# Two chunks of edge rows gathered later, and a histogram with 800 bins to a row, in a four-layer GNN kernel

## The chip, the cores and the metric

One core of one Trainium2 chip runs the whole program. The metric is the device time of one execution in microseconds (us). A core has five engines that run side by side: TensorE (PE), VectorE (DVE), ScalarE (ACT), GpSimd (POOL) and SyncE (SP). They wait for each other by semaphores. [...]

## The reference

Four graph layers run one after the other over 100000 nodes of 64 features and 50000 edges (src, dst; dst is sorted). Each layer normalises x, takes the positive part and adds its result to x:

```
# layer 0, two graph convolutions with self loops
deg = segment_sum(ones, d); dinv = rsqrt(deg)
agg = segment_sum((dinv[s] * dinv[d])[:, None] * x[s], d);  agg @ W.T + b
# layer 1, uses one row of edge_attr for each edge
msg = relu(x[src] + edge_attr);  agg = segment_sum(msg, dst)
out = relu(((1.0 + eps) * x + agg) @ W.T + b)
# layer 2, eight steps of attention
e = leaky_relu(s1[src] + s2[dst]);  a = edge_softmax(e, dst)
h = segment_sum(h[src] * a[:, None], dst);  th = th + h * temp[k + 1]
# layer 3, ten steps; it needs the out-degree of each node (how often it is a src)
m = (h * src_norm[:, None])[src];  h = segment_sum(m, dst) * dst_norm[:, None]
out = out + w[step + 1] * h
x = x + layer(relu(layernorm(x)))        # four times
```

## The kernel before, in words

**Layout.** The edges lie as 128 partitions times 392 columns ("seats"). The columns are cut into 28 chunks of 14. A node that receives no edge needs only dense arithmetic. Nodes are taken in 56 tiles of 1792 for that (the dense part). The others keep their row at a seat, in the tile X.

**Gathers.** GpSimd gathers rows of a table in DRAM by a list of indices, 128 rows with each instruction (`gather`, L483), so one chunk takes 14 instructions. The same engine scatters (`scatter`, L487). Both go through GpSimd's own DMA queue, in order.

**The preparation, up to about 3510 us.** GpSimd scatters each target's seat into `seatmap` (392 scatters). Beside that VectorE and TensorE count the out-degrees: for each of the 392 columns VectorE builds two one-hot tiles in f16, one of the source index's high part (L1320) and one of its low part (L1321, LOB = 1024 wide), and TensorE multiplies them into a table of NHI x LOB bins in PSUM (`count_nodes`). VectorE then does the first tiles of the dense part and waits for `map_loaded`, which SP signals when it has read the finished `seatmap`. After that GpSimd looks up the source of each edge and some chains of edges, gathers five chunks of edge rows (`attr_rows`), 392 columns of X, three more chunks by `attr_rows`, and 20 chunks by `edge_rows` (L622). An edge row is a row of `edge_attr` in the order of the seats. `edge_rows(c, s)` waits until the slot is free, copies 14 columns of indices and gathers 14 times into slot s: slot 0 is the tile `spare`, slot 1 is half of `G`. SP then stores the slot to `attr` in DRAM (`store_edges`). VectorE meanwhile ends the dense part and computes the first rows of table a (L1791 to L1798).

**The sweeps.** Sweep A gathers the 28 chunks of seats from tab_a, sweep B from tab_b, sweep C from tab_c. VectorE sums the gathered rows, and the layer's arithmetic gives the rows of the next table, which ACT stores. Only sweep C reads `attr` (its tile is `ea`, printed as shared). At the end of a sweep the sums that cross partitions are put right: GpSimd waits for the stored sums and gathers two small tiles (`front_sums`: tcar and FR), VectorE and TensorE compute one more row for each partition (`carry_in`, then `stage_b` or `stage_c` with R = 2), and GpSimd scatters it into the next table (`front_rows`). When that has landed, the next sweep begins. SP also waits for it before it loads the own rows of the next sweep.

**After sweep C** eight narrow sweeps (tables d) and ten narrower ones (tables e) follow, and the output is scattered. No line of the change is in these.

The order on each engine is the order of the program's text. No scheduler moves anything.

Of the kernel before, what the change touches and what calls it, by code (L numbers as in the profile page):

```python
# [3 lines left out]
def _build(nc, x, src, dst, edge_attr, W3, b3, W4, b4, W1, b1, eps, attn_w, temp, out):  # L4
# [30 lines left out]
    LOB = 1024  # L35
# [12 lines left out]
    with ctx:  # L48
# [177 lines left out]
        HI = HP[:, 0:2, :]  # L226
# [125 lines left out]
        EDGES = (NCH - MID) // 2  # L352
        assert MID + 2 * EDGES == NCH
# [7 lines left out]
        def _(sp):  # L361
# [61 lines left out]

            with sp.Fori(0, EDGES) as i:
                store_edges(2 * i + MID, 0)
                store_edges(2 * i + (MID + 1), 1)
# [11 lines left out]
            for k, t in (("a", tab_a), ("b", tab_b), ("c", tab_c)):  # L438
                if k == "c":
                    sp.wait_ge(attr_stored[0], 16 * MID)  # L440
                    sp.wait_ge(attr_stored[1], 16 * MID)
                    sp.wait_ge(edges_stored[0], 16 * EDGES)
                    sp.wait_ge(edges_stored[1], 16 * EDGES)
# [19 lines left out]
        def _(pool):  # L463
# [173 lines left out]
            with pool.Fori(1, EDGES) as i:  # L637
                edge_rows(2 * i + MID, 0)
                edge_rows(2 * i + (MID + 1), 1)
            for s in (0, 1):  # L640
                pool.wait_ge(edges_stored[s], 16 * EDGES)

# [71 lines left out]
            front_sums(raw, F_SEAT, F_TSEAT, D)  # L714
            front_rows(tab_b, F_TAB_W, rowsB[:, 0, :])
# [6 lines left out]
            front_sums(raw, F_SEAT, F_TSEAT, D)  # L722
            front_rows(tab_c, F_TAB_W, rowsC[:, 0, :])
# [305 lines left out]
        def _(pe):  # L1029
# [148 lines left out]
        def _(dve):  # L1178
# [134 lines left out]
            v.tensor_single_scalar(hi0, src0, LOB.bit_length() - 1, op=ALU.arith_shift_right)  # L1313
            v.tensor_single_scalar(lo0, src0, LOB - 1, op=ALU.bitwise_and).then_inc(dve_step, 1)
# [24 lines left out]
            v.tensor_scalar(lookN[0:NHI, :, 1], HI[0:NHI, :, :].rearrange("p a b -> p (a b)"), 1.0, None, ALU.max).then_inc(dve_step, 1)  # L1339
# [991 lines left out]
```

## Time and profile before

| what | us |
|---|---|
| median of 3 runs | 9275.63 (9274.99 to 9276.62) |
| the profiled execution, its own time | 9275.27 |
| span of the profiled execution | 9273.6 |
| POOL busy in the span | 6297.6 (68%) |
| DVE busy in the span | 5268.7 (57%) |
| PE busy in the span | 1598.9 (17%) |

The span runs from the first instruction to the last. The rest of the time (1.67 us) lies around it. Busy shares are means over stages in which different engines are late, so they do not say what an edit in one stage is worth. For that, the stretch of the edit has to be read by itself. An idle time is printed in brackets behind an instruction, with the event that ended it.

### The profile page before, as it was taken

Reading aid. Unit: us, or ns where it says so; the run is one execution under the profiler, and the core shown is the slowest. Engines: PE = TensorE matmul, PEld = TensorE weight load, DVE = VectorE, ACT = ScalarE, POOL = GpSimd, SP = SyncE. Lnnn points to the kernel's source line nnn. Section 1 sums busy time; section 2 is a strip of 40 time slices with the busy share of each in tenths; the row PEclk is TensorE's granted clock in tenths of the full one; section 3 lists DMA queues with packets and bytes.
Section 4 is the critical chain, followed back from the end, with each engine's and each line's share of the span. In section 5 each row is a group of like instructions: output and inputs, shape, how many; then the busy total and the mean of one; then the engine's idle time right before and its main releaser. Section 6 shows DMA issues by size and latency. Waiting matters only on the chain.

```text
span 9273.6 us, 59946 instructions
## 1 busy us (share of the span) xinstructions
PE 1598.9 (17%) x7434; PEld 1131.8 (12%) x7434; DVE 5268.7 (57%) x16349; ACT 581.8 (6%) x1205; POOL 6297.6 (68%) x6351
## 2 busy tenths in 40 slices
PE   5635231310355203530012200000000000000000
PEld 1124221210244202320012100000000000000000
DVE  6668464673888853446678777555548454333310
ACT  0012110100122101110000000000001000000000
POOL 6767766547777777767767577676556755677777
PEclk9855555555555555555555555555555555555555
DMA  0023111110344423333333322133322221433220
GB/s 11 4 78 108 59 61 34 66 40 0 89 134 129 120 84 82 95 82 91 91 97 113 84 46 49 42 46 42 37 30 72 48 45 41 43 42 40 35 27 19
DMA packets 604655, 568.99 MB, mean 61 GB/s; under 512 B 437740, under 2 KB 443809, under 8 KB 604496
## 3 DMA queue, kind: packets, MB, share of 16 engines
q0 software_dynamic: 189536, 151.31, 12.7%
q10 hardware_dynamic: 368192, 328.20, 10.7%
q1 hardware_dynamic: 46866, 88.94, 2.9%
q14 instruction: 56, 0.46, 0.0%
q8 instruction: 5, 0.08, 0.0%
HBM read 214.35 MB, written 357.06 MB: 62 GB/s over the span
## 4 chain that ended last, share of the span: by engine, by line
POOL 46%; issue 23%; DVE 18%; DMA 10%; POOLq 1%; DVEq 1%; PE 0%; SPq 0%; ACTq 0%; ACT 0%
POOL G L483 22%; POOL look L483 6%; DVE G L1821 5%; POOL X L483 4%; POOL pair L483 4%; POOL seatmap L487 4%; POOL out L487 3%; POOL spare L483 2%; DMA G<-tab_d,idxs 1%; DVE G L1811 1%; DMA alt_d<-G 1%; DVE xm L1370 1%; DMA G<-alt_d,idxs 1%; DVE st L1345 1%; DVE G L2103 1%
## 5 line engine op out<-in xcount | busy, mean ns | idle before, releaser
L483 POOL DMA_INDIRECT G<-tab_d,idxs x616 | 652.0, 1058 | 223.3 <-issue 178.3
L483 POOL DMA_INDIRECT look<-flagtab,idxs x588 | 613.2, 1043 | 206.7 <-issue 170.2
L483 POOL DMA_INDIRECT G<-tab_e,idxs x504 | 533.5, 1059 | 183.2 <-issue 151.9
L483 POOL DMA_INDIRECT G<-alt_e,idxs x420 | 445.0, 1060 | 157.7 <-issue 127.8
L483 POOL DMA_INDIRECT X<-in_x,dst_gat x392 | 417.0, 1064 | 154.5 <-issue 124.6
L483 POOL DMA_INDIRECT G<-tab_c,idxs x392 | 419.9, 1071 | 141.0 <-issue 111.2
L483 POOL DMA_INDIRECT G<-tab_b,idxs x392 | 419.1, 1069 | 141.1 <-issue 112.6
L483 POOL DMA_INDIRECT pair<-lookup,idxs x392 | 412.7, 1053 | 139.9 <-issue 116.1
L483 POOL DMA_INDIRECT G<-alt_d,idxs x392 | 408.8, 1043 | 141.6 <-issue 113.4
L2244 DVE TENSOR_TENSOR G<-G,chn 128x896 f32<-128x896 f32 x66 | 72.3, 1096 | 757.1 <-DMA G<-tab_e,idxs 409.2
L483 POOL DMA_INDIRECT G<-tab_a,idxs x392 | 396.7, 1012 | 142.7 <-issue 113.7
L487 POOL DMA_INDIRECT seatmap<-vals,idxs x392 | 397.7, 1015 | 140.7 <-issue 116.5
L1063 PE MATMUL TR<-w4T,shared 128*128 128x64 f32 x2356 | 464.6, 387 | 147.5 <-ACT shared L838 147.5
L1063 PEld LDWEIGHTS TR<-w4T,shared 128*128 128x128 f32 x2356 | 451.4, 298 | 241.3 <-issue 241.3
L1345 DVE BATCH_NORM_STATS2 st<-xin 128x6 f32<-128x64 f32 x3136 | 419.3, 211 | 61.4 <-DVE rowsC L1361 17.1
L1080 PE MATMUL HP<-ident,tcar 128*64 128x128 f32 (+1 forms) x21 | 8.7, 415 | 2523.6 <-DVEq L1281 2513.0
L1073 PE MATMUL TR<-w1Te,hT 64*128 64x64 f32 x1568 | 182.1, 420 | 1170.3 <-ACT hT L828 1170.3
L1821 DVE SCALAR_TENSOR_TENSOR G<-G,chn 128x64 f32<-128x64 f32 x1092 | 311.6, 285 | 39.1
L483 POOL DMA_INDIRECT G<-in_edge_attr,idxs x252 | 269.8, 1071 | 88.1 <-issue 75.3
L820 ACT ACTIVATE lnw<-lnw,lneps 128x14 f32<-128x14 f32 (+1 forms) x340 | 104.3, 307 | 3477.4 <-DVEq L1356 3454.7
L1073 PEld LDWEIGHTS TR<-w1Te,hT 64*128 64x128 f32 x1568 | 173.2, 327 | 1191.1 <-issue 1191.1
L1080 PEld LDWEIGHTS HP<-ident,tcar 128*64 128x64 f32 (+1 forms) x21 | 3.2, 151 | 2526.9 <-issue 2526.9
(491 smaller groups left out, 7515.0 us busy)
## 6 DMA issues: line engine op xcount, KB each, us to landing
raw<-G ACTq DMA_DIRECT2D x84, 448.0 KB, 3.6
tab_d<-rowsD ACTq DMA_DIRECT2D x56, 469.0 KB, 2.8
tab_d<-G ACTq DMA_DIRECT2D x56, 469.0 KB, 3.1
xin<-in_x SPq DMA_DIRECT2D x56, 448.0 KB, 5.7
tab_b<-rowsB ACTq DMA_DIRECT2D x56, 448.0 KB, 2.8
out<-shared ACTq DMA_DIRECT2D x56, 448.0 KB, 3.9
tab_c<-rowsC ACTq DMA_DIRECT2D x56, 448.0 KB, 2.5
alt_d<-G ACTq DMA_DIRECT2D x44, 469.0 KB, 2.8
```

The costliest lines, as they stand in the source:

```text
L483: pool.indirect_dma_start(to, None, table, bass.IndirectOffsetOnAxis(ap=index, axis=0), bounds_check=bound, oob_is_err=False).then_inc(s, 16)
L487: pool.indirect_dma_start(table, bass.IndirectOffsetOnAxis(ap=index, axis=0), frm, None, bounds_check=bound, oob_is_err=False).then_inc(s, 16)
L820: nc.scalar.activation(lnw[:, 4, 0:R], lnw[:, 3, 0:R], ACT.Sqrt, bias=lneps[:, 0:1], scale=1.0 / D).then_inc(sd_ready, 1)
L1063: last = nc.tensor.matmul(T[:, r * D:(r + 1) * D], U[:, r % 2, r // 2, :], w4T[:, :], start=True, stop=True)
L1073: last = nc.tensor.matmul(T[:, at:at + D], hT[h * D:(h + 1) * D, r // 2, :], w[h * D:(h + 1) * D, :], start=True, stop=True)
L1080: nc.tensor.transpose(to, frm, ident[0:n, 0:n]).then_inc(turned, 1)
L1345: last = v.bn_stats(st[:, r, :], xr[:, r, :])
L1370: v.tensor_tensor(xm[:, 0:R, :], to[:, :, 0:D], flat_rows(attn[:, k * D:(k + 1) * D], R), ALU.mult).then_inc(dve_step, 1)
L1811: v.scalar_tensor_tensor(G[:, s, j, 0:W], before, go[:, j:j + 1], G[:, s, j, 0:W], ALU.mult, ALU.add).then_inc(dve_step, 1)
L1821: v.scalar_tensor_tensor(G[:, s, j, 0:W], before, go[:, j:j + 1], G[:, s, j, 0:W], ALU.mult, ALU.add).then_inc(dve_step, 1)
L2103: v.tensor_tensor(g, g, wide(p, AW), ALU.mult).then_inc(dve_step, 1)
L2244: v.tensor_tensor(g, g, wide(chn[:, 1, :]), ALU.mult).then_inc(dve_step, 1)
```

## The change

The last two chunks of edge rows (26 and 27) leave the preparation. Chunk 26 is gathered behind `front_sums` at the end of sweep A, chunk 27 behind `front_sums` at the end of sweep B, both into slot 0 (`spare`). SP stores them before it loads own rows for sweeps B and C. GpSimd's wait for the store of slot 0 at the end of the preparation goes, the one for slot 1 stays, and its number drops by one.

A second edit lies in the histogram. LOB drops from 1024 to 800, so the table has 125 rows of 800 bins and not 98 of 1024. The one-hot of the low part is 800 wide, each of the two products 400 columns. High and low part of the source index are no longer a shift and a mask (two instructions over 392 columns) but a division by 800 with a correction (seven instructions).

```
--- before.py
+++ after.py
@@ -32,7 +32,7 @@
     TILE = P * CH
     NT = -(-N // TILE)
     assert NT % 2 == 0
-    LOB = 1024
+    LOB = 800
     NHI = -(-N // LOB)
     PAD = 1 << 20
     BIG = 1 << 22
@@ -223,7 +223,8 @@
         HP = ctx.enter_context(nc.psum_tensor("HP", [P, 4, 512], f32))
         TR1 = ctx.enter_context(nc.psum_tensor("TR1", [P, 1024], f32))
         MI = HP[:, 3, :]
-        HI = HP[:, 0:2, :]
+        HALF = LOB // 2
+        HI = HP[:, 0:2, 0:HALF]
 
         iotas = sem("iotas")
         cleared = sem("cleared")
@@ -350,6 +351,8 @@
         assert SPLIT % 2 == 0 and len(dead_rows) == K3
         HEAD, MID = 5, 8
         EDGES = (NCH - MID) // 2
+        LATE = NCH - 2
+        EARLIER = EDGES - 1
         assert MID + 2 * EDGES == NCH
         LEAD, LEVELS = 1, 4
         DURING = [7, 3, 2, 1, 1]
@@ -421,7 +424,7 @@
                 sp.sem_inc(sp_waited, 1)
                 sp.dma_start(seats(attr, 0, c), edge_slot[s]).then_inc(edges_stored[s], 16)
 
-            with sp.Fori(0, EDGES) as i:
+            with sp.Fori(0, EARLIER) as i:
                 store_edges(2 * i + MID, 0)
                 store_edges(2 * i + (MID + 1), 1)
             for s in (0, 1):
@@ -436,11 +439,14 @@
             r_fs = Reached(sp, "sp_fs")
             r_st = {k: Reached(sp, f"sp_stored_{k}", FIRST) for k in "bc"}
             for k, t in (("a", tab_a), ("b", tab_b), ("c", tab_c)):
+                if k == "b":
+                    store_edges(LATE, 0)
                 if k == "c":
+                    store_edges(LATE + 1, 0)
                     sp.wait_ge(attr_stored[0], 16 * MID)
                     sp.wait_ge(attr_stored[1], 16 * MID)
-                    sp.wait_ge(edges_stored[0], 16 * EDGES)
-                    sp.wait_ge(edges_stored[1], 16 * EDGES)
+                    sp.wait_ge(edges_stored[0], 16 * (EARLIER + 2))
+                    sp.wait_ge(edges_stored[1], 16 * EARLIER)
                 if k == "a":
                     sp.wait_ge(seats_stored["a"][0], FIRST + 16 * NCH // 2)
                     sp.wait_ge(seats_stored["a"][1], FIRST + 16 * NCH // 2)
@@ -634,11 +640,10 @@
             for h in (0, 1):
                 pool.wait_ge(attr_stored[h], 16 * MID)
             edge_rows(MID + 1, 1, True)
-            with pool.Fori(1, EDGES) as i:
+            with pool.Fori(1, EARLIER) as i:
                 edge_rows(2 * i + MID, 0)
                 edge_rows(2 * i + (MID + 1), 1)
-            for s in (0, 1):
-                pool.wait_ge(edges_stored[s], 16 * EDGES)
+            pool.wait_ge(edges_stored[1], 16 * EARLIER)
 
             def sweep(table, idx, W):
 
@@ -712,6 +717,7 @@
             pool.sem_inc(pool_waited, 1)
             sweep(tab_a, idxA, D)
             front_sums(raw, F_SEAT, F_TSEAT, D)
+            edge_rows(LATE, 0)
             front_rows(tab_b, F_TAB_W, rowsB[:, 0, :])
             pool.wait_ge(stored["b"], r_stored["b"].more(16 * NCH))
             pool.sem_inc(pool_waited, 1)
@@ -720,6 +726,7 @@
             pool.sem_inc(pool_waited, 1)
             sweep(tab_b, idxA, D)
             front_sums(raw, F_SEAT, F_TSEAT, D)
+            edge_rows(LATE + 1, 0)
             front_rows(tab_c, F_TAB_W, rowsC[:, 0, :])
             pool.wait_ge(stored["c"], r_stored["c"].more(16 * NCH))
             pool.sem_inc(pool_waited, 1)
@@ -1097,7 +1104,7 @@
                 pe.sem_inc(pe_waited, 1)
                 for h in (0, 1):
                     end = nc.tensor.matmul(HI[0:NHI, h, :], hot_hi[:, j % NHOT, 0:NHI],
-                                           hot_lo[:, j % NHOT, h * 512:(h + 1) * 512],
+                                           hot_lo[:, j % NHOT, h * HALF:(h + 1) * HALF],
                                            start=first, stop=last)
                 end.then_inc(hot_used, 1)
 
@@ -1310,8 +1317,18 @@
             v.tensor_copy(cc[:, :], MI[:, 128:129]).then_inc(dve_step, 1)
             dve.wait_ge(dve_step, nth())
 
-            v.tensor_single_scalar(hi0, src0, LOB.bit_length() - 1, op=ALU.arith_shift_right)
-            v.tensor_single_scalar(lo0, src0, LOB - 1, op=ALU.bitwise_and).then_inc(dve_step, 1)
+            low, off = early(17), early(18)
+            v.tensor_scalar(hi0, src0, 1.0 / LOB, -0.48, ALU.mult, ALU.add).then_inc(dve_step, 1)
+            dve.wait_ge(dve_step, nth())
+            v.scalar_tensor_tensor(low, hi0, float(-LOB), src0, ALU.mult, ALU.add).then_inc(dve_step, 1)
+            dve.wait_ge(dve_step, nth())
+            v.tensor_scalar(off, low, 0.0, None, ALU.is_lt)
+            v.tensor_scalar(lo0, low, float(LOB), None, ALU.is_ge).then_inc(dve_step, 1)
+            dve.wait_ge(dve_step, nth())
+            v.tensor_tensor(off, lo0, off, ALU.subtract).then_inc(dve_step, 1)
+            dve.wait_ge(dve_step, nth())
+            v.tensor_tensor(hi0, hi0, off, ALU.add)
+            v.scalar_tensor_tensor(lo0, off, float(-LOB), low, ALU.mult, ALU.add).then_inc(dve_step, 1)
             dve.wait_ge(dve_step, nth())
 
             def one_hot(j, wait):
@@ -1336,7 +1353,7 @@
                     one_hot(j, True)
             v.tensor_scalar(src0, src0, 0, None, ALU.max)
             dve.wait_ge(hot_used, r_hot.more(NHOT))
-            v.tensor_scalar(lookN[0:NHI, :, 1], HI[0:NHI, :, :].rearrange("p a b -> p (a b)"), 1.0, None, ALU.max).then_inc(dve_step, 1)
+            v.tensor_scalar(lookN[0:NHI, :, 1].rearrange("p (a b) -> p a b", a=2), HI[0:NHI, :, :], 1.0, None, ALU.max).then_inc(dve_step, 1)
             dve.wait_ge(dve_step, nth())
 
             def norm(xr, to, R):
```

On GpSimd, before, from the end of the preparation to the start of sweep B; L626 is the index copy of `edge_rows`, L653 that of a sweep:

```order
L626 COPY idxs<-eidx 128x14
L483 DMA G<-in_edge_attr,idxs 128x64 x14
L487 DMA tab_a<-fown,fidx 150176x64
...
L483 DMA tcar<-raw,fidx 128x64
L483 DMA FR<-raw,fidx 128x64
L487 DMA tab_b<-rowsB,fidx 150176x64
L653 COPY idxs<-idxA 128x14
```

The same in the changed kernel, where these lines are L632, L489, L493 and L658:

```order
L632 COPY idxs<-eidx 128x14
L489 DMA G<-in_edge_attr,idxs 128x64 x14
L493 DMA tab_a<-fown,fidx 150176x64
...
L489 DMA tcar<-raw,fidx 128x64
L489 DMA FR<-raw,fidx 128x64
L632 COPY idxs<-eidx 128x14
L489 DMA spare<-in_edge_attr,idxs 128x64 x14
L493 DMA tab_b<-rowsB,fidx 150176x64
L658 COPY idxs<-idxA 128x14
```

One index copy and 14 gathers now stand between the gather of FR and the scatter into tab_b. The same stands before the scatter into tab_c.

On SP, before, between the own loads of sweeps B and C (the loop over chunks is one pair of rows):

```order
L458 DMA xin<-tab_b 128x896
L458 DMA xin<-tab_b 128x896
L458 DMA xin<-tab_c 128x896
L460 DMA shared<-attr 128x896
```

The same in the changed kernel:

```order
L464 DMA xin<-tab_b 128x896
L464 DMA xin<-tab_b 128x896
L425 DMA attr<-spare 128x896
L464 DMA xin<-tab_c 128x896
L466 DMA shared<-attr 128x896
```

The store of chunk 27 now stands ahead of the loads of sweep C, and that of chunk 26 in the same way ahead of those of sweep B.

## Rows read from the trace of the kernel before

**Rows 1.** The page's chain that ended last, by engine and by line.
```profile
POOL 46%; issue 23%; DVE 18%; DMA 10%; POOLq 1%; DVEq 1%; PE 0%; SPq 0%; ACTq 0%; ACT 0%
```
**Rows 2.** Timeline of POOL, end of preparation: start, length, engine, line, operands, idle before.
```profile
3447.36 0.20 POOL L626 COPY idxs<-eidx 128x14 int32 x1
...
3466.48 0.20 POOL L626 COPY idxs<-eidx 128x14 int32 x1
...
3485.58 0.20 POOL L626 COPY idxs<-eidx 128x14 int32 x1
3486.66 1.02 POOL L483 DMA_INDIRECT G<-in_edge_attr,idxs  x1 [0.87 <-POOL idxs L626]
...
3503.70 1.00 POOL L483 DMA_INDIRECT G<-in_edge_attr,idxs  x1 [0.30 <-issue]
3511.31 1.03 POOL L487 DMA_INDIRECT tab_a<-fown,fidx  x1 [6.61 <-issue]
```
**Rows 3.** Chain of waits, end of preparation: start, length, what.
```profile
3503.70 2.46 DMA G<-in_edge_attr,idxs
3506.42 3.51 DMA attr<-G
3511.31 2.15 DMA tab_a<-fown,fidx
```
**Rows 4.** Timeline of DVE, end of preparation.
```profile
3389.83 0.45 DVE L1798 COPY fown<-rowsA 128x128 f32<-128x128 f32 x1
3513.53 0.11 DVE L1804 MEMSET carry<- 128x67 f32 x1 [123.25 <-DMA tab_a<-fown,fidx]
```
**Rows 5.** Timeline of all engines, end of sweep A.
```profile
4071.23 1.00 POOL L483 DMA_INDIRECT FR<-raw,fidx  x1 [0.30 <-issue]
...
4089.44 1.03 POOL L487 DMA_INDIRECT tab_b<-rowsB,fidx  x1 [17.20 <-DVEq L1858]
...
4092.51 0.19 POOL L653 COPY idxs<-idxA 128x14 int32 x1 [2.04 <-DMA tab_b<-rowsB,fidx]
```
**Rows 6.** Timeline of all engines, end of sweep B and start of sweep C.
```profile
4670.77 1.00 POOL L483 DMA_INDIRECT FR<-raw,fidx  x1 [0.30 <-issue]
...
4681.75 1.03 POOL L487 DMA_INDIRECT tab_c<-rowsC,fidx  x1 [9.97 <-DVEq L1943]
...
4684.89 0.33 SPq L460 DMA_DIRECT2D shared<-attr  x1
...
4705.48 1.09 DVE L1972 TENSOR_TENSOR G<-G,shared 128x896 f32<-128x896 f32 x1 [21.19 <-DMA G<-tab_c,idxs]
```
**Rows 7.** Timeline of POOL, the slowest chunk of edge rows.
```profile
3238.57 1.11 POOL L626 COPY idxs<-eidx 128x14 int32 x1
3260.27 0.20 POOL L626 COPY idxs<-eidx 128x14 int32 x1
```
**Rows 8.** Chain of waits, an edge gather that landed late.
```profile
3066.93 6.25 DMA G<-in_edge_attr,idxs
```
**Rows 9.** Groups of instructions, 50 to 620 us: busy, mean ns, idle.
```profile
L1099 PE MATMUL HP<-X 128*98 128x512 f16 x784 | 260.1, 427 | 127.8 <-DVEq L1323 126.6
L1321 DVE TENSOR_SCALAR X<-X,chn 128x1024 f16<-128x1024 f16 x392 | 203.4, 519 | 0.0
L1320 DVE TENSOR_SCALAR X<-X,chn 128x128 f16<-128x128 f16 x392 | 104.2, 266 | 87.2 <-DVE X L1321 77.0 <-PE HP L1099 5.9
```
**Rows 10.** Timeline of DVE before the histogram, at its end, and behind map_loaded.
```profile
50.96 0.36 DVE L1313 TENSOR_SCALAR X<-X 128x392 int32<-128x392 int32 x1
...
438.14 0.40 DVE L1337 TENSOR_SCALAR X<-X 128x392 int32<-128x392 int32 x1 [0.30 <-DVE X L1321]
...
620.84 0.69 DVE L1484 COPY X<-X 98x1024 f32<-98x1024 f32 x1 [66.12 <-DMA X<-seatmap]
```
**Rows 11.** POOL in three stretches, histogram, first dense tiles, VectorE idle: us, busy (x instructions).
```profile
61.00:440.00 379.00, 269.81 (x298) 0.91 0.02 0
440.00:555.00 115.00, 79.77 (x85) 0.54 0.25 85
555.00:616.50 61.50, 44.58 (x51) 0.50 0.04 8
```
**Rows 12.** Timeline of DVE, 896 f32 columns with one and with two inputs.
```profile
4118.13 1.09 DVE L1929 TENSOR_TENSOR agg<-G,xin 128x896 f32<-128x896 f32 x1
...
4706.61 0.63 DVE L1974 TENSOR_SCALAR G<-G 128x896 f32<-128x896 f32 x1
```

More of the change, by code:

```diff
@@ L34, in _build @@
     assert NT % 2 == 0
-    LOB = 1024
+    LOB = 800
     NHI = -(-N // LOB)
@@ L225, in _build @@
         MI = HP[:, 3, :]
-        HI = HP[:, 0:2, :]
+        HALF = LOB // 2
+        HI = HP[:, 0:2, 0:HALF]
         iotas = sem("iotas")
@@ L352, in _build @@
         EDGES = (NCH - MID) // 2
+        LATE = NCH - 2
+        EARLIER = EDGES - 1
         assert MID + 2 * EDGES == NCH
@@ L422, in store_edges @@
                 sp.dma_start(seats(attr, 0, c), edge_slot[s]).then_inc(edges_stored[s], 16)
-            with sp.Fori(0, EDGES) as i:
+            with sp.Fori(0, EARLIER) as i:
                 store_edges(2 * i + MID, 0)
@@ L636, in _ @@
             edge_rows(MID + 1, 1, True)
-            with pool.Fori(1, EDGES) as i:
+            with pool.Fori(1, EARLIER) as i:
                 edge_rows(2 * i + MID, 0)
                 edge_rows(2 * i + (MID + 1), 1)
-            for s in (0, 1):
-                pool.wait_ge(edges_stored[s], 16 * EDGES)
+            pool.wait_ge(edges_stored[1], 16 * EARLIER)
             def sweep(table, idx, W):
@@ L714, in _ @@
             front_sums(raw, F_SEAT, F_TSEAT, D)
+            edge_rows(LATE, 0)
             front_rows(tab_b, F_TAB_W, rowsB[:, 0, :])
@@ L1311, in _ @@
             dve.wait_ge(dve_step, nth())
-            v.tensor_single_scalar(hi0, src0, LOB.bit_length() - 1, op=ALU.arith_shift_right)
-            v.tensor_single_scalar(lo0, src0, LOB - 1, op=ALU.bitwise_and).then_inc(dve_step, 1)
+            low, off = early(17), early(18)
+            v.tensor_scalar(hi0, src0, 1.0 / LOB, -0.48, ALU.mult, ALU.add).then_inc(dve_step, 1)
+            dve.wait_ge(dve_step, nth())
+            v.scalar_tensor_tensor(low, hi0, float(-LOB), src0, ALU.mult, ALU.add).then_inc(dve_step, 1)
+            dve.wait_ge(dve_step, nth())
+            v.tensor_scalar(off, low, 0.0, None, ALU.is_lt)
+            v.tensor_scalar(lo0, low, float(LOB), None, ALU.is_ge).then_inc(dve_step, 1)
+            dve.wait_ge(dve_step, nth())
+            v.tensor_tensor(off, lo0, off, ALU.subtract).then_inc(dve_step, 1)
+            dve.wait_ge(dve_step, nth())
+            v.tensor_tensor(hi0, hi0, off, ALU.add)
+            v.scalar_tensor_tensor(lo0, off, float(-LOB), low, ALU.mult, ALU.add).then_inc(dve_step, 1)
             dve.wait_ge(dve_step, nth())
@@ L1338, in _ @@
             dve.wait_ge(hot_used, r_hot.more(NHOT))
-            v.tensor_scalar(lookN[0:NHI, :, 1], HI[0:NHI, :, :].rearrange("p a b -> p (a b)"), 1.0, None, ALU.max).then_inc(dve_step, 1)
+            v.tensor_scalar(lookN[0:NHI, :, 1].rearrange("p (a b) -> p a b", a=2), HI[0:NHI, :, :], 1.0, None, ALU.max).then_inc(dve_step, 1)
             dve.wait_ge(dve_step, nth())
```

10 lines of the change are left out of this document (7 added, 3 removed).

## The prediction

> **What bounds the kernel now.** I first read the chain that ended last. GpSimd holds 46% of it, and the 23% of "issue" is mostly the 0.30 us between two of its gathers [rows 1]. So the question for each edit is whether GpSimd is late at that place. I read four places.
>
> At the end of the preparation GpSimd gathers edge rows without a pause, a chunk every 19.1 us [rows 2]. The chain runs through its last gather (2.46 us to land), SP's store of the slot (3.51 us) and the scatter into tab_a (2.15 us) [rows 3]. VectorE had its rows for that scatter ready at 3390.28 and then waited 123.25 us [rows 4]. GpSimd alone sets the start of sweep A.
>
> At the end of sweep A it is the other way round. GpSimd has gathered FR at 4072.23 and then stands idle for 17.20 us, until VectorE and TensorE have the row that it scatters [rows 5]. At the end of sweep B the same wait is only 9.97 us [rows 6], for this layer has no hidden products.
>
> In the histogram VectorE sets the pace, since TensorE waits 126.6 us for it [rows 9]. But VectorE then waits 66.12 us for the seat map that GpSimd scatters [rows 10], so this stretch, too, is GpSimd's.
>
> **Part 1, two chunks leave the preparation.** From index copy to index copy the last full chunks take 3466.48 - 3447.36 = 19.12 and 3485.58 - 3466.48 = 19.10 us [rows 2]. The loop makes one round less, and what follows it keeps its shape: last gather, store of slot 1, scatter. The wait for slot 0 that goes was not the later one. What is late next is VectorE, at 3390.28 [rows 4], and the scatter moves from 3511.31 to about 3473, so 83 us are left. SP's small transfers behind its store loop move with it. Gain: **38.2 us**, all on the path.
>
> **Part 2, chunk 26 at the end of sweep A.** Its copy and 14 gathers take from 3485.58 to 3504.70, 19.1 us, when nothing disturbs them [rows 2]. Put behind FR they end at 4072.23 + 19.1 = 4091.35, and with the usual 0.30 us the scatter into tab_b is issued at 4091.65 and not at 4089.44. So 17 of the 19 us lie in the wait, and 2.2 us come on the path. Queued behind the chunk are that scatter, then SP, VectorE and GpSimd itself, which all wait for it to land. The chunk cannot be shorter, since its gathers already stand at 1.00 + 0.30. It can be longer: the slowest one took 3260.27 - 3238.57 = 21.7 us [rows 7], which would make it 4.8 us. VectorE has little to do in this wait, so I take **2.2**.
>
> **Part 3, chunk 27 at the end of sweep B.** FR ends at 4671.77, and 19.1 + 0.3 us later it is 4691.2; the scatter stood at 4681.75 [rows 6]. That is 9.4 us, or 12.0 with the slowest chunk. Half of it runs beside VectorE's last normalisation, so I take **9.9**, near the low end.
>
> The chunk ahead of tcar and FR is no issue, since these two are issued first and the queue keeps order. On SP the two stores stand before own loads. Chunk 27's last gather is issued at about 4689.9, lands 2.46 us later and its store 3.51 us after that [rows 3], at 4696. The loads of sweep C then start there and not at 4684.89, and their rows are first wanted at 4705.48 + 9.9 = 4715 [rows 6]. A transfer of the same size took 3.51 us, so some 14 us are left for three of them. Cost nothing; if a load took longer than that, sweep C would start later by the excess. For sweep B there is still more room, since only an own load has to come.
>
> **Part 4, the histogram.** A build of 1024 columns takes 519 ns and one of 128 takes 266 [rows 9], which is 0.282 ns a column. 224 columns less save 63 ns, times 392 builds 24.8 us. The division adds five instructions over 392 columns, about 0.4 to 0.6 us each with their waits by the 0.36 of L1313 [rows 10], some 3 us. VectorE is done 22 us earlier, and its idle time of 66 us becomes 88. The path gets nothing of that directly. It gets something through GpSimd, which is slower beside the histogram: 379.00 / 298 = 1.272 us per instruction there, 61.50 / 51 = 1.206 while VectorE is idle [rows 11]. 22 us at the quiet rate and not at the loud one are 22 / 1.272 x 0.066 = 1.1 us. The copy of the map over 800 columns instead of 1024 saves 0.1 of its 0.69 us [rows 10]. The most that this can be worth is the histogram's whole toll, 298 x 0.066 = 19.7 us; the least is 0. I take **1.2**. TensorE has room: if its granted clock fell from 0.91 to the 0.50 of the later stretches [rows 11], that is from near 2.4 to 1.2 GHz, its two products would be slower than the builds, and VectorE's 66 us of idle time would take that up.
>
> The page "SBUF — State Buffer" of the Trainium skill (section "Who interferes with whom") says that a VectorE copy or tensor_scalar in a two-port mode and GpSimd exclude each other for the whole instruction. By that the shorter builds would also free GpSimd while the histogram runs: 12% of 19.7 us, 2.4 us more, and the sum would be 9245.6. The trace shows the toll, and not which instruction takes it.
>
> **Sum.** Against the profiled execution's own time: 9275.3 - 38.2 + 2.2 + 9.9 - 1.2 = **9248.0 us**. The median of the runs is 0.4 us above that execution, which is nothing here.
>
> **Rivals.**
>
> *The last scatter is late in the queue.* It now stands behind 14 gathers, where it had an empty queue and landed in 2.15 us [rows 3]. An edge gather in a crowded stretch took 6.25 us [rows 8]. At 4.1 us more for each end it is 8.2, and the time 9256. Against it: in the same steady stream the last gather lands 2.46 us after its issue [rows 3], with an issue every 1.31 us, so no backlog stands there. 8%.
>
> *Both late chunks are slow ones.* 21.7 us each [rows 7] adds 2.6 and 2.1 to the sum, 9253. For it: both run beside VectorE and the stores of the next table. Against it: the slow chunks fell into the dense part, with far more transfers. 8%.
>
> *The builds lose their fast form, and it is slower than before.* 0.282 ns a column is far below what f32 tiles of 896 columns take, 0.63 us with one input and 1.09 us with two [rows 12]. Were an 800-wide build to run at the 1.09 us rate, it would take 0.97 us, 0.45 more, and VectorE would be 392 x 0.45 + 3 = 181 us later. 66 us of that are idle time now, so the seat map would be waited for by 115 us less and the lookups start 115 us later: 9275.3 - 38.2 + 12.1 + 115 = 9364. It decides from the point where builds cost (66 + 26) / 392 = 0.23 us more, that is 0.75 us each. At the 0.63 us rate a build takes 0.56, and nothing would be seen. 4%.
>
> The page "VectorE: DVE Perf Modes" (section "What auto-detection actually checks") has a rule for it: the mode with four results a cycle is taken where all tensors are 16-bit and the outer dimensions even. 800 is even, so by that rule the form stays and this rival falls. No row shows a build of 800.
>
> *The preparation ends elsewhere.* If something else held the start of sweep A, the 38.2 us would be gone and the time 9275.3 + 12.1 - 1.2 = 9286. VectorE's wait of 123.25 us [rows 4] speaks against it; what speaks for it is only that other waits of GpSimd there (the stores of table a) show no row of their own. 3%.
>
> **Chances and range.** The forecast holds 77%, the rivals 8, 8, 4 and 3. The range takes in the two rivals near the forecast, and below it the 2.4 us and a little of the histogram's toll: 9242 to 9257. A measurement of this kernel tells 0.2% from no change, 18.6 us, so "faster" ends at 9257.0. Faster: the forecast, the slow chunks and half of the queue rival, less a margin, 86%. Same: 8%. Slower: 6%, from the last two rivals.
>
> **What would show it.** In the changed kernel's profile the scatter into tab_a should stand at about 3472, 39 us earlier than before, with VectorE's wait ahead of sweep A at 84 us. GpSimd's idle time before the scatters into tab_b and tab_c should be 0.3 us, and both chunks there 19 to 20 us long. From FR to the scatter it should be 19.4 and about 19.9 us. The build should take 0.46 us and VectorE's wait for the seat map 88 us. The sweeps themselves should keep their lengths. The forecast is wrong if a scatter there takes over 3 us to land, if VectorE waits for `ea` at the start of sweep C, or if the preparation is shorter by other than 38 to 41 us.

## The result, and the profile after

| kernel | median us (lowest to highest) | before beside it | ratio, 95% interval |
|---|---|---|---|
| changed | 9246.40 (9242.15 to 9252.75), 8 runs | 9275.31 | 0.9969 (0.9960 to 0.9979) |
| changed, once more | 9244.55 (9237.44 to 9252.33), 9 runs | 9267.39 | 0.9974 (0.9964 to 0.9984) |

The forecast was 9248.0 us, with a range from 9242 to 9257. The change is faster by 0.31%, and all of that interval lies beyond 0.2%. The median of the kernel before differs by 8 us between the two groups of runs, so small terms cannot be read from times. I read them from marks in the traces. In the profiled execution the span fell from 9273.6 to 9244.6 us.

The end of the preparation in the changed kernel, in the timeline of POOL (start, length, engine, line, operands, idle before). Three of 14 gathers of the last chunk are shown:

```profile
3445.51 0.21 POOL L632 COPY idxs<-eidx 128x14 int32 x1
3446.59 1.02 POOL L489 DMA_INDIRECT G<-in_edge_attr,idxs  x1 [0.87 <-POOL idxs L632]
3447.92 1.01 POOL L489 DMA_INDIRECT G<-in_edge_attr,idxs  x1 [0.30 <-issue]
...
3463.64 1.00 POOL L489 DMA_INDIRECT G<-in_edge_attr,idxs  x1 [0.30 <-issue]
3471.20 1.03 POOL L493 DMA_INDIRECT tab_a<-fown,fidx  x1 [6.56 <-issue]
```

The last copy stood at 3485.58 [rows 2] and stands at 3445.51 now, and the wait behind the chunk has kept its 6.6 us. The chain there has kept its three steps, too, which were 2.46, 3.51 and 2.15 us [rows 3] (start, length, what):

```profile
3463.64 2.49 DMA G<-in_edge_attr,idxs
3466.38 3.50 DMA attr<-G
3471.20 2.14 DMA tab_a<-fown,fidx
```

VectorE was ready long before, as in [rows 4]. Its wait is 86.56 us instead of 123.25 (timeline of DVE):

```profile
3386.63 0.23 DVE L1815 COPY fown<-rowsA 128x128 f32<-128x128 f32 x1
3473.41 0.11 DVE L1821 MEMSET carry<- 128x67 f32 x1 [86.56 <-DMA tab_a<-fown,fidx]
```

The ends of sweeps A and B in the timeline (POOL, SP's queue and, in the last row, DVE):

```profile
4030.66 1.00 POOL L489 DMA_INDIRECT FR<-raw,fidx  x1 [0.30 <-issue]
4031.67 0.20 POOL L632 COPY idxs<-eidx 128x14 int32<-128x14 int32 x1
...
4051.08 1.03 POOL L493 DMA_INDIRECT tab_b<-rowsB,fidx  x1 [0.30 <-issue]
...
4054.18 0.19 POOL L658 COPY idxs<-idxA 128x14 int32 x1 [2.06 <-DMA tab_b<-rowsB,fidx]
...
4630.16 1.00 POOL L489 DMA_INDIRECT FR<-raw,fidx  x1 [0.30 <-issue]
4631.18 0.20 POOL L632 COPY idxs<-eidx 128x14 int32<-128x14 int32 x1
...
4651.42 1.03 POOL L493 DMA_INDIRECT tab_c<-rowsC,fidx  x1 [0.30 <-issue]
4652.63 0.35 SPq L425 DMA_DIRECT2D attr<-spare  x1
...
4656.40 0.33 SPq L466 DMA_DIRECT2D shared<-attr  x1
...
4675.09 1.09 DVE L1989 TENSOR_TENSOR G<-G,shared 128x896 f32<-128x896 f32 x1 [21.10 <-DMA G<-tab_c,idxs]
```

The waits of 17.20 us [rows 5] and 9.97 us [rows 6] are gone, and 0.30 us stands in their place: the chunk now ends last. From FR to the scatter it was 18.21 and 10.98 us [rows 5, 6] and is 20.42 and 21.26, so 2.21 and 10.28 us came on the path. The scatter still lands so that the index copy of sweep B waits 2.06 us for it, 2.04 before [rows 5]. The last row shows the start of sweep C: VectorE waits for its gathers as before [rows 6], not for `ea`, whose load SP issued at 4656.40.

The map, where SP reads the seat map and stores the lookup table. These rows answer to the last row of [rows 10]:

```profile
616.62 0.29 SPq L404 DMA_DIRECT2D X<-seatmap  x1
621.81 0.58 DVE L1501 COPY X<-X 125x800 f32<-125x800 f32 x1 [79.91 <-DMA X<-seatmap]
622.47 0.27 SPq L406 DMA_DIRECT2D lookup<-X  x1
...
631.39 0.20 POOL L538 COPY idxs<-X 128x14 int32 x1 [15.99 <-DMA lookup<-X]
```

The same rows of before:

```profile
617.57 0.34 SPq L401 DMA_DIRECT2D X<-seatmap  x1
621.62 0.33 SPq L403 DMA_DIRECT2D lookup<-X  x1
...
626.71 0.20 POOL L532 COPY idxs<-X 128x14 int32 x1 [10.36 <-DMA lookup<-X]
```

This is what the forecast did not see. SP starts the load 0.95 us earlier (a step that scatters by more than that from one execution to the next), and yet GpSimd begins its lookups 4.7 us later. The same bytes took longer both ways: from the load's issue to VectorE's copy 5.2 us instead of 3.3, and from the store's issue to GpSimd's copy 8.9 instead of 5.1.

The histogram itself (groups, 50 to 620 us: busy, mean ns, idle), beside [rows 9]:

```profile
L1106 PE MATMUL HP<-X 128*125 128x400 f16 x784 | 270.2, 452 | 102.1 <-DVEq L1340 96.1
...
L1338 DVE TENSOR_SCALAR X<-X,chn 128x800 f16<-128x800 f16 x392 | 185.0, 472 | 0.0
L1337 DVE TENSOR_SCALAR X<-X,chn 128x128 f16<-128x128 f16 x392 | 104.3, 266 | 87.1 <-DVE X L1338 64.3 <-PE HP L1106 18.6
```

POOL in the same three stretches as [rows 11]:

```profile
61.00:423.00 362.00, 257.29 (x283) 0.75 0.02 0
423.00:541.00 118.00, 84.15 (x90) 0.53 0.24 83
541.00:615.50 74.50, 54.56 (x61) 0.50 0.03 7
```

A build takes 472 ns instead of 519. TensorE's granted clock in the histogram is 0.75 instead of 0.91. Of VectorE's idle time there 18.6 us are now put down to TensorE instead of 5.9, but the sum of its idle time is the same, 87.1 us and 87.2 before [rows 9], so the slower products delay no build.

### The profile page after: what moved, and what is told of

It reads as the page before. It is cut to its first block, busy times and chain, and to the rows that moved or that the text cites. A ratio compares the mean times of both kernels' runs of the same rounds, so it can differ in the third digit from the quotient of the medians.

```text
span 9244.6 us, 59940 instructions
## 1 busy us (share of the span) xinstructions
PE 1608.8 (17%) x7434; PEld 1156.5 (13%) x7434; DVE 5256.8 (57%) x16354; ACT 582.1 (6%) x1205; POOL 6301.4 (68%) x6351
## 3 DMA queue, kind: packets, MB, share of 16 engines
q0 software_dynamic: 189536, 151.31, 11.7%
## 4 chain that ended last, share of the span: by engine, by line
POOL 44%; issue 23%; DVE 21%; DMA 10%; POOLq 1%; DVEq 1%; SPq 0%; PE 0%; ACTq 0%; ACT 0%
POOL G L489 21%; DVE G L1838 6%; POOL look L489 6%; POOL X L489 4%; POOL pair L489 4%; POOL seatmap L493 4%; POOL out L493 3%; POOL spare L489 2%; DVE st L1362 1%; DMA G<-tab_d,idxs 1%; DVE G L1828 1%; DMA alt_d<-G 1%; DVE xm L1387 1%; DMA G<-alt_d,idxs 1%; DVE G L2120 1%
## 5 line engine op out<-in xcount | busy, mean ns | idle before, releaser
L489 POOL DMA_INDIRECT G<-tab_d,idxs x616 | 656.8, 1066 | 223.1 <-issue 181.5
L489 POOL DMA_INDIRECT look<-flagtab,idxs x588 | 610.7, 1039 | 206.6 <-issue 170.2
L489 POOL DMA_INDIRECT G<-tab_e,idxs x504 | 534.7, 1061 | 185.4 <-issue 168.5
L489 POOL DMA_INDIRECT G<-alt_e,idxs x420 | 445.4, 1061 | 158.8 <-issue 127.5
L489 POOL DMA_INDIRECT X<-in_x,dst_gat x392 | 414.5, 1057 | 149.7 <-issue 124.2
L489 POOL DMA_INDIRECT G<-tab_c,idxs x392 | 420.0, 1071 | 141.4 <-issue 112.5
L489 POOL DMA_INDIRECT G<-tab_b,idxs x392 | 416.4, 1062 | 141.5 <-issue 111.7
L489 POOL DMA_INDIRECT pair<-lookup,idxs x392 | 412.7, 1053 | 139.9 <-issue 116.0
L489 POOL DMA_INDIRECT G<-alt_d,idxs x392 | 407.4, 1039 | 141.6 <-issue 114.7
L493 POOL DMA_INDIRECT seatmap<-vals,idxs x392 | 401.1, 1023 | 140.9 <-issue 116.7
L489 POOL DMA_INDIRECT G<-tab_a,idxs x392 | 396.9, 1013 | 142.0 <-issue 111.5
L489 POOL DMA_INDIRECT G<-in_edge_attr,idxs x238 | 255.2, 1072 | 84.9 <-issue 70.3
```

What stands on the lines that cost most here:

```text
L489: pool.indirect_dma_start(to, None, table, bass.IndirectOffsetOnAxis(ap=index, axis=0), bounds_check=bound, oob_is_err=False).then_inc(s, 16)
L493: pool.indirect_dma_start(table, bass.IndirectOffsetOnAxis(ap=index, axis=0), frm, None, bounds_check=bound, oob_is_err=False).then_inc(s, 16)
```

## The experiments

Two theories. **W**: GpSimd is the path, a gather costs its 1.31 us wherever GpSimd is late, and nothing where GpSimd would only wait for another engine. **T**: the 4.7 us at the map come from the number of rows of the table, since the largest divisor of that number up to 16 sets how many DMA engines carry the transfer: 14 for 98 rows, 5 for 125. This rule stands in the Trainium skill, page "DMA: Bandwidth & Descriptors", section "Why a DMA increments its semaphore by 16 and not by 1". It was not weighed in the forecast. The trace agrees (experiment 4).

The marks of all kernels, from one profiled execution each. "Lookup wait" is GpSimd's idle time ahead of the first lookup. "To tab_a" is the start of the scatter into tab_a, and the next three columns are the distances from mark to mark, the last one to the end of the span.

| kernel | lookup wait | to tab_a | tab_a to tab_b | tab_b to tab_c | tab_c to end |
|---|---|---|---|---|---|
| before | 10.4 | 3511.3 | 578.1 | 592.3 | 4591.9 |
| changed | 16.0 | 3471.2 | 579.9 | 600.3 | 4593.2 |
| changed, once more | 16.3 | 3476.5 | 580.1 | 600.7 | 4588.6 |
| only the chunks | 10.4 | 3472.3 | 580.4 | 602.6 | 4584.9 |
| only the bins | 16.2 | 3512.0 | 579.9 | 590.7 | 4581.2 |
| 128 rows of 784 | 8.9 | 3468.3 | 580.4 | 601.3 | 4586.2 |
| chunks left out | 16.5 | 3476.4 | 577.2 | 590.4 | 4580.1 |
| slot wait later | 16.3 | 3475.4 | 580.1 | 601.2 | 4585.5 |
| three late | 9.0 | 3446.0 | 579.0 | 602.3 | 4582.7 |
| 127 rows of 788 | 52.3 | 3536.5 | 580.3 | 600.3 | 4588.0 |
| both at A | 16.2 | 3473.9 | 599.3 | 590.4 | 4587.2 |
| low one-hot twice | 132.8 | 3638.3 | 577.8 | 591.9 | 4582.3 |

Behind tab_c the kernels differ only in SP's store of a late chunk, and the sums of sweep C start 23.7 us behind the scatter with it (4651.42 to 4675.09) and without it [rows 6]. Yet that stretch differs by 13 us from execution to execution. The stretches from tab_a to tab_b and from tab_b to tab_c keep within 2.7 us in kernels that do the same in them.

**0. The changed kernel once more**, on the chip of all experiments but 4 and 6.

> The changed kernel once more, on the same chip as the three that follow. Theory W and T both expect the distances between marks of the first profile: from the scatter into tab_a to that into tab_b 580 us, from there to tab_c 600 to 602, GpSimd idle 16 us before the first lookup; ratio to the kernel before 0.9969. Rival D (most of the gain was drift between executions): a ratio above 0.998.

Measured: 0.9974 (0.9964 to 0.9984). The median lies under rival D's mark of 0.998, though the interval reaches just past it. The distances are those of the first profile, 580.1 and 600.7 us, so rival D falls by the marks.

**1. Only the chunks.** The bins edit undone.

```
-    LOB = 800
+    LOB = 1024
-            v.tensor_scalar(hi0, src0, 1.0 / LOB, -0.48, ALU.mult, ALU.add).then_inc(dve_step, 1)
...
+            v.tensor_single_scalar(hi0, src0, LOB.bit_length() - 1, op=ALU.arith_shift_right)
+            v.tensor_single_scalar(lo0, src0, LOB - 1, op=ALU.bitwise_and).then_inc(dve_step, 1)
```

> The two chunks are moved as in the change; the histogram keeps 98 rows of 1024 bins. Theory T (the 125-row table makes the two transfers of the map slower, because a transfer's outer size sets how many DMA engines carry it): the first lookup gather stands at 627.8 us as before, DMA share in the lookup store stays near 0.93, the scatter into tab_a moves by 38.2, those into tab_b and tab_c by 36 and 28 us, time 9247 us, 1 to 5 us under a kernel with both edits apart from drift. Rival F (the forecast's term: the histogram edit is worth 1.2 us): the first lookup gather stands where it does in the changed kernel or later, time 9249 us.

Measured: 9241.83 us (7 runs) beside 9267.43, ratio 0.9971 (0.9960 to 0.9982). The lookup wait is 10.4 us again. The first gather of the lookups stood at 628.9 us; it was at 627.8 before and at 632.5 in the changed kernel, so rival F falls. The gain in time is that of the whole change, within the interval: the chunks are what made it faster.

**2. Only the bins.** The chunks edit undone, LOB = 800 kept.

```
-            with pool.Fori(1, EARLIER) as i:
+            with pool.Fori(1, EDGES) as i:
...
-            edge_rows(LATE, 0)
...
-            edge_rows(LATE + 1, 0)
```

> Only the histogram edit (125 rows of 800 bins), no chunk moved. Theory T: GpSimd's last seat map scatter is 1 us earlier, the map's load takes 5.2 and the lookup's store 8.9 us instead of 3.3 and 5.1, the first lookup gather stands at 632.5 instead of 627.8 us, the end of the preparation is late by 0 to 4.7 us and the time is 9275 to 9280 us. Rival F (worth 1.2 us): 9274 us and the first lookup gather at 626.6 us. VectorE's build takes 0.46 us by both.

Measured: 9270.24 us (11 runs) beside 9267.43, ratio 1.0002 (0.9993 to 1.0011). The lookup wait is 16.2 us, the first lookup gather stood at 632.6 us. Theory T has its mark, and rival F, with 626.6 us, falls again. In time the edit is worth nothing that 11 runs can tell, between 6 us gained and 10 lost, and the scatter into tab_a was late by only 0.7 us.

**3. 128 rows of 784 bins.**

```
-    LOB = 800
+    LOB = 784
```

> Both edits of the change with 128 rows of 784 bins instead of 125 rows of 800; the bytes and the work of each engine are the same within 2%. Theory T (engines used = largest divisor of the outer size up to 16: 14 for 98 rows, 5 for 125, 16 for 128): DMA share in the lookup store 0.9 or more, the load of the map 3.2 and the store 4.9 us, the first lookup gather at 626.5 us, that is 6 us earlier than in the changed kernel, time 9240 to 9246 us. Rival S (the transfers are slower because their rows are shorter, 3.2 and 6.4 KB instead of 4 and 8 KB): rows of 3.1 KB are at least as slow, the first lookup gather at 632 us or later, time 9246 us.

Measured: 9237.47 us (5 runs) beside 9267.43, ratio 0.9965 (0.9951 to 0.9978). The lookup wait is 8.9 us, 7 less than with 125 rows of nearly the same length. Rival S, which blamed the short rows, falls. The first lookup gather stands at 623.7 us, and I had expected 626.5: the load took 3.3 us (3.2 expected), but the store 3.7 and not 4.9, and the seat map was done 1.7 us earlier in this execution. The time lies under the 9240 to 9246 that I expected, but these were counted from 9275 us before, and the ratio is the one that they mean. There follow windows inside the lookup's store. The last three numbers are PE's granted clock, the busy share of the 16 DMA engines and GB/s. The kernel before:

```profile
622.40:626.20 3.80, 0.00 (x0) 0.00 (x0) 0.00 (x0) 0.00 (x0) 0.00 (x0) 0.50 0.93 287
```

The changed kernel:

```profile
623.20:630.80 7.60, 0.00 (x0) 0.00 (x0) 0.00 (x0) 0.00 (x0) 0.00 (x0) 0.50 0.45 152
```

128 rows of 784:

```profile
619.40:622.20 2.80, 0.00 (x0) 0.00 (x0) 0.00 (x0) 0.00 (x0) 0.00 (x0) 0.50 0.93 317
```

**4. 127 rows of 788 bins.** 127 is prime.

```
-    LOB = 800
+    LOB = 788
```

> The changed kernel with 127 rows of 788 bins instead of 125 of 800. 127 is prime. Theory T (engines used = largest divisor of the outer size up to 16, so one engine here and five before): from the rows of the changed kernel, about 3 us of the map's load and 7 of the lookup's store scale with 1 over the engines, so load and store take some 18 and 37 us and GpSimd stands idle for 50 to 60 us ahead of the first lookup and not 16; DMA share in the store near 0.06; time 9285 us. Rival S (many or short rows are slow by themselves): the idle time is 16 us as with 125 rows, time 9244 us.

Measured: one run, 9306.77 us beside 9269.75. The timeline of the map:

```profile
628.89 0.25 SPq L404 DMA_DIRECT2D X<-seatmap  x1
646.55 0.57 DVE L1501 COPY X<-X 127x788 f32<-127x788 f32 x1 [109.38 <-DMA X<-seatmap]
647.20 0.24 SPq L406 DMA_DIRECT2D lookup<-X  x1
...
679.92 0.20 POOL L538 COPY idxs<-X 128x14 int32 x1 [52.26 <-DMA lookup<-X]
```

Windows inside the load and inside the store, with the same columns as above:

```profile
632.00:646.00 14.00, 0.00 (x0) 0.00 (x0) 0.00 (x0) 0.00 (x0) 0.00 (x0) 0.50 0.06 26
650.00:679.50 29.50, 0.00 (x0) 0.00 (x0) 0.00 (x0) 0.00 (x0) 0.00 (x0) 0.50 0.11 40
```

Load and store took 17.7 and 32.7 us and the lookup wait was 52.3, inside the expected 50 to 60. In the load the busy share is 0.06, one engine of 16. In the store it is 0.11; SP's load of xin runs in the same window. With 98, 125, 127 and 128 rows of the same total size the lookup wait is 10.4, 16.0, 52.3 and 8.9 us, and the divisor rule orders these. The time was 22 us above what I expected. GpSimd's seat map was done late by some 12 us, and the same rule accounts for it. SP first clears `seatmap` by a store that is cut into the same rows (L388), and GpSimd's first scatter waits for it. The chain of waits shows this store (start, length, what), first in the changed kernel, then here:

```profile
28.22 10.73 DMA seatmap<-X
28.22 23.54 DMA seatmap<-X
```

The first scatter stands at 41.4 us there and at 53.4 here, and at 41.1 in the kernel before. So the cut of the table reaches a third transfer, which costs the changed kernel 0.2 us. The other part of the excess is open: the first pass of lookups took 607.8 us from its first gather to its last, where the others took 594 to 596.

**5. The chunks left out.** Chunks 26 and 27 are gathered nowhere.

```
                 if k == "b":
-                    store_edges(LATE, 0)
+                    sp.dma_start(seats(attr, 0, LATE), spare[:, :, :]).then_inc(edges_stored[0], 16)
...
-            edge_rows(LATE, 0)
...
-            edge_rows(LATE + 1, 0)
```

> The changed kernel without the gathers of chunks 26 and 27 (their rows in attr hold those of another chunk; the stores stay). Theory W (only what is longer than GpSimd's wait costs): GpSimd's idle times ahead of the scatters into tab_b and tab_c are 17.2 and 10.0 us again, the time is 2.2 + 10.3 = 12.5 us under that of the changed kernel, 9234 us. Rival Q (the late gathers also cost by their place in the queue or by slowing the engines beside them): more than 15 us under it, 9231 us or less. Rival N (the waits have another floor, such as the stores of the next table): less than 9 us under it, 9237 us or more.

Measured: 9225.73 us (5 runs) beside 9267.43, ratio 0.9953 (0.9940 to 0.9967). That is 0.0016 under the changed kernel's first ratio, 15 us, and 0.0021 under its second, which was taken on the same chip, 19 us. The intervals hold both W's 12.5 and Q's 15 and more, so the time does not decide between the two. The marks are sharper. The scatters into tab_b and tab_c wait for VectorE again:

```profile
4053.57 1.03 POOL L493 DMA_INDIRECT tab_b<-rowsB,fidx  x1 [15.95 <-DVEq L1873]
...
4643.99 1.03 POOL L493 DMA_INDIRECT tab_c<-rowsC,fidx  x1 [9.98 <-DVEq L1958]
```

From tab_a to tab_c the four kernels without late chunks (before, only the bins, this one, low one-hot twice) took 1170.4, 1170.6, 1167.6 and 1169.6 us. The six with one late chunk at each end took 1180.2, 1180.8, 1183.0, 1181.7, 1181.3 and 1180.6 (changed, once more, only the chunks, 784 bins, slot wait later, 788 bins). The means are 1169.6 and 1181.3: up to tab_c the late chunks cost 11.7 us. Forecast were 2.2 + 9.9 = 12.1. What the time has beyond that lies behind tab_c (4580.1 us here, 4593.2 and 4588.6 in the changed kernel). Kernels without a late chunk have 4580.1 to 4591.9 us there, so a cost of the chunks in that stretch is neither shown nor excluded.

**6. Both at the end of sweep A.** Chunk 27 behind chunk 26, into a free part of shared.

```
             edge_rows(LATE, 0)
+            pool.tensor_copy(idxs[:, 1, :], cols(eidx, LATE + 1)).then_inc(pool_step, 1)
...
+            for j in range(CH):
+                gather(ea[:, 0, j, :], edge_attr, idxs[:, 1, j:j + 1], edges_gathered[0])
...
-            edge_rows(LATE + 1, 0)
```

> The changed kernel with chunk 27 gathered right behind chunk 26 at the end of sweep A, into a free part of the tile shared, and nothing at the end of sweep B. Theory W (a wait of 17.2 us hides 17.2 us and no more): from the scatter into tab_a to that into tab_b 599 us instead of 580, from there to tab_c 591 instead of 601, GpSimd's idle time ahead of the scatter into tab_c 10.0 us again, time 9 us over the changed kernel. Rival Q (a second chunk costs more than its length because the store of the first one, the own rows of sweep B and the gathers meet): over 603 us to tab_b or first sums of sweep B late, 13 us or more over the changed kernel.

Measured: 9251.48 us (10 runs) beside 9269.75, ratio 0.9979 (0.9970 to 0.9989). From tab_a to tab_b it took 599.3 us (599 expected), from tab_b to tab_c 590.4 (591), and the wait there was back:

```profile
4652.67 1.01 POOL L491 DMA_INDIRECT FR<-raw,fidx  x1 [0.30 <-issue]
4663.65 1.03 POOL L495 DMA_INDIRECT tab_c<-rowsC,fidx  x1 [9.97 <-DVEq L1967]
```

With 14 more gathers at this end, the stretch is 19.4 us longer than in the changed kernel (579.9), so a chunk outside a wait costs its whole 19.1 us. This prices the wait of sweep B: left empty, it gives nothing.

**7. The slot's wait later.** GpSimd waits for slot 1 inside sweep A.

```
-            pool.wait_ge(edges_stored[1], 16 * EARLIER)
...
                     for s in (0, 1):
+                        if table is tab_a and s == 1:
+                            pool.wait_ge(edges_stored[1], 16 * EARLIER)
```

> The changed kernel with GpSimd's wait for the last store of slot 1 moved from ahead of the scatter into tab_a to the first gathers of sweep A that overwrite this slot. Theory W (a wait of GpSimd costs its length wherever nothing hides it): the 6.6 us idle ahead of the scatter into tab_a shrink to 0.3, sweep A starts 6.2 us earlier, time 6 us under the changed kernel. Rival S (SP sets the start, with its store and its small transfers): the scatter is earlier but the own rows of chunk 0 or the sums of chunk 0 are late by as much, no gain.

Measured: 9240.86 us (7 runs), and beside it the changed kernel 9244.55, both against 9267.39: 0.9970 (0.9959 to 0.9982) and 0.9974 (0.9964 to 0.9984). The 6.6 us ahead of the scatter are gone:

```profile
3456.04 0.20 POOL L632 COPY idxs<-eidx 128x14 int32 x1
...
3475.45 1.04 POOL L493 DMA_INDIRECT tab_a<-fown,fidx  x1 [0.30 <-issue]
...
3499.11 0.28 DVE L1839 SCALAR_TENSOR_TENSOR G<-carry,chn,G 128x64 f32<-128x64 f32 x1 [21.04 <-DMA G<-tab_a,idxs]
```

From the chunk's copy to the scatter it is 19.4 us and was 25.7. The first sums come 23.7 us behind the scatter, as before the change (3535.09 and 3511.31), so SP is not late. In time the difference of 3.7 us lies inside the intervals. The mark shows the gain, the time alone does not.

**8. The low one-hot built twice**, in the kernel before.

```
                 v.tensor_scalar(hot_lo[:, j % NHOT, :], iota16[:, :], chn[:, 1, j:j + 1], None, ALU.is_equal).then_inc(dve_step, 1)
+                dve.wait_ge(dve_step, nth())
+                v.tensor_scalar(hot_lo[:, j % NHOT, :], iota16[:, :], chn[:, 1, j:j + 1], None, ALU.is_equal).then_inc(dve_step, 1)
```

> The kernel before with the low one-hot built twice for each column, one after the other with a wait between. It prices the idle time of VectorE behind the histogram. Theory W (66 us of VectorE's time are free there): 392 x (0.48 + 0.2) = 270 us more in the histogram, of which 66 are hidden, so the first lookup gather stands 200 us later, near 830 us, and the time is 9470 us. Rival H (VectorE's later waits of 176 us for the lookups and 373 us for the chains take it up as well): the first lookups are late, but the preparation ends less than 100 us later, time under 9370 us.

Measured: one run, 9391.88 us beside 9267.39, that is 124 us more. I had priced the wait between the builds at 0.2 us; the groups (50 to 760 us) show 14.0 / 392 = 0.04:

```profile
L1323 DVE TENSOR_SCALAR X<-X,chn 128x1024 f16<-128x1024 f16 x392 | 193.3, 493 | 14.0
```

So 207 us were added and not 270. The first lookup gather came at 759.1 us and not at 627.8, 131 us later, and the scatter into tab_a 127 us later (3638.3). VectorE ended the histogram 193.9 us later (632.08 and 438.14) and not 207, since the first of the two builds took 494 ns instead of 519 [rows 9], which is 9.8 us over 392 builds, and its idle time shrank by 3.3 us. 193.9 - 66.1 = 127.8 us is what the idle time of [rows 10] leaves, 3.4 us from the 131.2 measured. Rival H falls: once the map is late, VectorE's later waits give almost nothing back. The time, 9392 us and not 9470, shows that the size of my expectation was wrong.

**9. Three late chunks, the waits ahead of tcar used as well**, and 784 bins. At the end of sweep A 7 gathers stand ahead of tcar and 14 behind FR, and the same at the end of sweep B. The preparation ends with a chunk in slot 0.

```
             sweep(tab_a, idxA, D)
+            late_rows(LATE, ea[:, 0, :, :], oidx[:, :], 0, HALFCH)
             front_sums(raw, F_SEAT, F_TSEAT, D)
-            edge_rows(LATE, 0)
+            late_rows(LATE, ea[:, 0, :, :], oidx[:, :], HALFCH, CH, False)
+            late_rows(LATE + 1, ea[:, 1, :, :], idxs[:, 0, :], 0, HALFCH)
```

> Three chunks late instead of two, and the waits for the stored sums ahead of tcar and FR used too: at the end of sweep A 7 gathers ahead of tcar and 14 behind FR, at the end of sweep B 7 ahead and 14 behind; last chunk of the preparation in slot 0, so that the wait for slot 1 is over when it ends; 128 rows of 784 bins. Theory W: preparation 19.1 shorter for the chunk and 6.3 for the wait, waits ahead of tcar shrink from 10.4 to under 1 us with tcar issued at the same distance from the last sweep gather, sweep A's end costs 2.5 and sweep B's 10.3 us as now, and 7 us for the transfers of the map: 32 us under the changed kernel, ratio to the kernel before 0.9935. Rival P (gathers ahead of tcar delay the stores of the sums that tcar waits for): tcar later by 3 us or more at each end, 25 us under it or less.

Measured: 9209.87 us (9203.58 to 9215.61, 5 runs) beside 9267.39, ratio 0.9935 (0.9921 to 0.9949). That is the ratio expected, 35 us under the changed kernel beside it (32 expected), and no kernel measured here is faster. The end of sweep A in the timeline of POOL:

```profile
3991.74 1.00 POOL L496 DMA_INDIRECT G<-tab_a,idxs  x1 [0.30 <-issue]
3992.76 0.20 POOL L728 COPY oidx<-eidx 128x14 int32<-128x14 int32 x1
...
4001.70 1.00 POOL L496 DMA_INDIRECT shared<-in_edge_attr,oidx  x1 [0.31 <-issue]
4003.28 1.00 POOL L496 DMA_INDIRECT tcar<-raw,fidx  x1 [0.58 <-issue]
...
4025.01 1.03 POOL L500 DMA_INDIRECT tab_b<-rowsB,fidx  x1 [0.30 <-issue]
```

From the last gather of the sweep to tcar it is 11.5 us, and was 4069.93 - 4058.48 = 11.5 before. At the end of sweep B it is 12.1 us (4592.77 to 4604.85) and was 11.6. So seven gathers lie in each of these waits for at most 0.5 us, and rival P falls.

## Why the prediction was right, and which step of it was not

**Two chunks leave the preparation, -38.2 us.** Right in kind and nearly in size. In the first pair of profiles the scatter into tab_a moved by 40.1 us with both edits, in the second profile of the changed kernel by 34.8, in the kernel with only the chunks by 39.0. So the forecast's own sign of being wrong (other than 38 to 41 us) was met in the second profile. In the two profiles of the changed kernel the lookups start 4.7 and 4.6 us later, by the histogram term below, so the move of the scatter mixes two terms. From the first lookup gather to the scatter into tab_a, the three executions with all chunks in the preparation (before, only the bins, low one-hot twice) took 2883.5, 2879.4 and 2879.2 us. Six without the last two chunks (changed, once more, only the chunks, 784 bins, left out, both at A) took 2838.7 to 2844.6 (788 bins, with its slow lookups, is left out). The means are 2880.7 and 2842.5, and the difference is 38.2 us.

**Chunk 26, +2.2 us.** Measured 2.21 from FR to the scatter.

**Chunk 27, +9.9 us.** Measured 10.28. Its first gather took 1.73 us and a later one 1.11 and not 1.00, both while VectorE normalised, which is 0.8 us where I had put 0.5. That VectorE is the cause is not shown.

**Loads of sweep C, nothing.** Right: VectorE waits for gathers there, and the `ea` load is issued 19 us ahead of its use.

**The histogram, -1.2 us.** This term failed. The part that was worked out came near: GpSimd finished the seat map 0.95 us earlier (1.1 forecast), and the copy of the map took 0.58 instead of 0.69 us. The first of these cannot be told from chance, though: SP issues the load at 617.6 and 618.6 us in two executions with 98 rows (before, only the chunks) and between 616.2 and 620.9 in the six with 125. VectorE was done with the histogram 15.2 us earlier (438.14 to 422.91), not 22, since the builds saved 47 and not 63 ns: 18.4 us, less 3.1 for the division, which I had put at 3. But the step "the same bytes, so the same transfers" was never written down, and it was wrong. Load and store of the table grew by 1.9 and 3.8 us, because 125 rows go over fewer DMA engines than 98 (experiments 2, 3 and 4). At the first lookup the edit costs 4.7 us where it was to gain 1.2. VectorE's wait for the map was forecast at 88 us and is 79.9. In the time of the whole kernel that error of 6 us cannot be seen (ratio of only the bins 1.0002). Whether the 4.7 us are lost in the end is open: with only the bins, 0.7 us of them were left at the scatter into tab_a in one execution, in a stretch that scatters by 4 to 6 us. For a loss speaks experiment 8, where 127 of 131 us were left.

**The rivals.** The late scatter in the queue did not happen: the wait behind it was 2.06 and 2.08 us at the two ends. The slow chunks did not either. The builds kept their fast form, (472 - 266) / 672 = 0.31 ns a column, so with the rule of the page "VectorE: DVE Perf Modes" of the Trainium skill (section "What auto-detection actually checks"), used in the forecast, the trace agrees. By the other page of the Trainium skill used there, "SBUF — State Buffer" (section "Who interferes with whom"), shorter builds would also have freed GpSimd in the histogram; here the trace shows no such gain. In one and the same window, 61 to 423 us, GpSimd did 283 instructions in both kernels and was busy for 257.27 us before and 257.29 us after. That something else holds the start of sweep A is excluded by experiments 1 and 7.

The forecast of 9248.0 and the 9246.26 of the profiled execution agree partly by luck. From the first lookup gather to the last gather of X, where no edit is, the execution of the changed kernel took 3013.2 - 632.5 = 2380.7 us, that of before 3020.7 - 627.8 = 2392.9, and the changed kernel once more 2389.8. This scatter between executions, and the 13 us behind tab_c, are larger than the error of any term. What can be called right are the terms that the marks confirm, and not the sum.

## What to carry to other kernels

An engine that is late in one stage and waits in another is worth looking at gather by gather: work moved into its wait is free up to the length of the wait and costs its full length beyond it, and this held within 2 us with 14, 21 and 28 gathers at the end of sweep A and with 14 and 21 at the end of sweep B. Look for every wait of that engine, and not only the one that the change uses; the one just ahead was 10 us long and as good as free. And when a table is cut anew, the outer size of its transfers changes with it: give it a number of rows with a large divisor up to 16, as 98 or 128, and no prime.

## What the runs showed of the hardware that was not expected

The share of the 16 DMA engines in a store from 98, 125, 127 and 128 rows was 0.93, 0.45, 0.11 and 0.93, with other transfers in the window (0.06 in the load from 127 rows, where nothing else ran), and GpSimd's wait ahead of the lookups 10.4, 16.0, 52.3 and 8.9 us.

TensorE's granted clock in the histogram fell from 0.91 of its full 2.4 GHz to 0.75 when the products went from 512 to 400 columns at nearly the same spacing. So more of the stretch ran at the lower of the two levels, 1.2 GHz. It is 0.73 to 0.75 in all nine executions with products of 392 to 400 columns, and 0.91 and 0.93 in the two with products of 512 and single builds. A product of 400 columns took 452 ns in the mean, and one of 512 columns had taken 427 [rows 9]. The smaller product was slower, and TensorE's busy time rose from 260.1 to 270.2 us. In experiment 8 the products of 512 columns came further apart, since VectorE took longer between them, and the granted clock was 1.00 in the same window (61 to 423 us). So the runs show that the clock moved with the cut of the histogram, and not what it follows.
